# Closing steps with attention and the second MLP product ahead of the turn, and both space tiles' softmax in one step

**Trace summary.** How to read it: one execution, slowest core, us unless ns; L and a number is a source line. 1 busy time by engine, 2 the same in 40 slices (tenths; PEclk the granted TensorE clock), 3 DMA queues, 4 the chain that set the end, 5 groups by cost and what they waited for, 6 DMA issues and landing times.

```text
span 2090.1 us, 59648 instructions
## 1 busy us (share of the span) xinstructions
PE 1839.4 (88%) x22080; PEld 1603.2 (77%) x22080; DVE 1235.0 (59%) x2536; ACT 1261.5 (60%) x3142; POOL 754.0 (36%) x1373
## 2 busy tenths in 40 slices
PE   6697899999788789999978889999987987999987
PEld 3576688888777678888877768888877766888976
DVE  5655666675535566667535556667663556666652
ACT  2454577777445467678644447777763545777753
POOL 4565232232336422333224632323232652323220
PEclk8899999999889999999989999999998999999998
DMA  4132100000023200000003320000001323000000
GB/s 116 41 81 73 35 13 10 9 5 18 19 71 84 65 25 9 10 13 1 24 20 87 78 65 9 13 10 9 5 23 42 92 72 91 13 10 24 28 9 16
DMA packets 82782, 75.25 MB, mean 36 GB/s; under 512 B 21072, under 2 KB 73304, under 8 KB 82520
## 3 DMA queue, kind: packets, MB, share of 16 engines
q1 hardware_dynamic: 82520, 71.65, 12.9%
HBM read 18.13 MB, written 3.15 MB: 10 GB/s over the span
## 4 chain that ended last, share of the span: by engine, by line
PE 49%; DVE 23%; issue 12%; POOL 7%; ACT 4%; SPq 2%; DMA 2%; DVEq 1%; POOLq 0%; ACTq 0%
PE ps L718 13%; PE ps L700 10%; PE ps L706 5%; PE ps L600 4%; DVE p L913 4%; DVE mx L902 4%; POOL kbd L1235 4%; PE ps L550 3%; DVE h L886 3%; PE ps L662 3%; DVE sm L921 3%; PE ps L569 2%; POOL rstd L1226 2%; PE ps L635 2%; PE ps L556 2%
## 5 line engine op out<-in xcount | busy, mean ns | idle before, releaser
L1235 POOL TENSOR_SCALAR kbd<-k,mask 128x256 f32<-128x256 f32 (+1 forms) x1024 | 442.0, 452 | 277.6 <-ACT q L1063 277.0
L886 DVE TENSOR_TENSOR h<-h,ps 128x384 f32<-128x384 f32 (+1 forms) x192 | 105.9, 552 | 432.2 <-PE ps L718 342.6
L718 PE MATMUL ps<-w,gt 128*128 128x192 f32 x1536 | 275.2, 338 | 12.5 <-ACT ot_all L1103 11.8
L1087 ACT ACTIVATE p<-p 128x768 f32<-128x768 f32 x192 | 162.0, 844 | 195.8 <-DVE p L913 193.8
L718 PEld LDWEIGHTS ps<-w,gt 128*128 128x128 f32 x1536 | 256.3, 196 | 19.3 <-ACT ot_all L1103 12.7
L1226 POOL TENSOR_TENSOR rstd_t<-ve_t,mhalf 128x2 f32<-128x2 f32 x64 | 44.9, 702 | 586.3 <-DVE ve_t L857 586.3
L700 PEld LDWEIGHTS ps<-x,w 128*128 128x128 f32 x1536 | 196.4, 210 | 52.0 <-ACT x L1047 29.6
L921 DVE TENSOR_REDUCE sm<-p 128x12 f32<-128x768 f32 (+1 forms) x192 | 182.2, 949 | 88.4 <-ACT p L1087 88.1
L600 PE MATMUL ps<-kbd,q 64*32 64x128 f32 (+1 forms) x4608 | 203.9, 322 | 33.8 <-DVE p L913 33.7
L700 PE MATMUL ps<-x,w 128*128 128x128 f32 x1536 | 208.7, 298 | 26.9 <-ACT x L1047 26.6
L1121 ACT ACT_TABLE_LOAD x63 | 80.8, 1283 | 247.8 <-PE ps L706 247.8
(11 more groups left out here) (98 smaller groups left out, 3522.4 us busy)
## 6 DMA issues: line engine op xcount, KB each, us to landing
ptt<-p SPq DMA_DIRECT2D x256, 96.0 KB
ostage<-ot_all SPq DMA_DIRECT2D x64, 192.0 KB, 2.6
stage<-xt_all SPq DMA_DIRECT2D x64, 128.0 KB, 2.1
stage<-xt_all SPq DMA_DIRECT2D x128, 32.0 KB, 1.9
h<-in_x SPq DMA_DIRECT2D x8, 384.0 KB, 6.7
xt_all<-in_x SPq DMA_DIRECT2D x1, 3072.0 KB, 13.3
out<-h SPq DMA_DIRECT2D x16, 192.0 KB, 2.0
w<-in_L_conv_W SPq DMA_DIRECT2D x4, 576.0 KB
```

What stands on the lines that cost most here:

```text
L718: mm = pe.matmul(bank(O0, t * D, (t + 1) * D), gt[g.u][:, m, t * P:(t + 1) * P], w2[:, m, :], start=(m == 0), stop=(m == MT - 1))
L886: dve.tensor_tensor(rows(g), rows(g), src.rearrange("p (t d) -> p t d", t=GT), ALU.add)\
L1087: act.activation(pr[g.u][t][:, :], pr[g.u][t][:, :], ACT.Exp).then_inc(exp_done, inc)
L1235: ins = pool.tensor_scalar(kb[:, j, :], k[:, :], mask[:, j:j + 1], 0.0, ALU.mult, ALU.add)
```

**Timings so far.**

| what | value |
|---|---|
| time, median of 3 | 2094.92 us |
| time of the profiled execution | 2092.16 us |
| its span | 2090.1 us |
| TensorE (PE) busy | 1839.4 us, 88% |
| VectorE (DVE) busy | 1235.0 us, 59% |
| ScalarE (ACT) busy | 1261.5 us, 60% |
| GpSimd (POOL) busy | 754.0 us, 36% |
| mean granted TensorE clock | 0.948 of full speed |
| chain that ended last, by engine | PE 49%, DVE 23%, issue 12%, POOL 7%, ACT 4% |
| a space step of layer 2, from 1026.9 us | 20.9 us, clock 1.00 |
| the two closing steps after it | 25.0 us at clock 0.86, 24.7 us at 0.79 |
| the step after them | 17.2 us, clock 0.80 |

**Reference program.**

```python
def block(h, p):
    x = _layer_norm(h, lts, ltb)
    h = h + _axial_attn(x, wq_t, wk_t, wv_t, wo_t, bot, 'time')    # over the 32 times of a place
    x = _layer_norm(h, lss, lsb)
    h = h + _axial_attn(x, wq_s, wk_s, wv_s, wo_s, bos, 'space')   # over the 64 places of a time
    x = _layer_norm(h, l2s, l2b)
    ff = jax.nn.gelu(x @ w1 + bb1) @ w2 + bb2                      # 192 -> 768 -> 192
    return (h + ff, None)
# _axial_attn, 12 heads of 16 channels:
w = softmax(einsum(q, k) * 16 ** -0.5, axis=-1)
a = einsum(w, v)
return a @ Wo + bo
```

**Change tried.** On VectorE the row sum and normalising multiply of a space group's second tile move from the next step to the end of the step that takes its scores, and the maximum and subtraction of that tile move ahead of them (in steps with the MLP even ahead of the first tile's row sum). ScalarE takes both exponentials ahead of the GELU in steps with the MLP. In the closing steps the rest of the space attention and the down product stand ahead of the layer-norm turns and the MLP's first product. In the steps without the MLP the value product of the next group moves forward, and in step 17 the last time group's output and the turn of the weights stand behind the query and key products. On the DMA queue the staging of the out projection's input is issued before the time weights are set apart. No instruction is added or taken away, and the loops over layers and steps stay as they are.

```diff
--- before.py
+++ after.py
@@ -136,6 +136,11 @@
         self.now_t, self.now_s = (self.of(self.now, kind) for kind in "ts")
         self.old_t, self.old_s = (self.of(self.old, kind) for kind in "ts")
         self.old2_t = self.of(self.old2, "t")
+
+        soon = not self.mlp and not (self.new_s and self.new.c >= 2)
+        beside = self.new and not self.new.apart
+        self.closing = self.mlp and not self.now_s
+        self.v_soon, self.v_late = beside and soon, beside and not soon
 
     @staticmethod
     def of(g, kind):
@@ -454,10 +459,10 @@
             def step(s):
                 if s.next and s.next.kind == "t":
                     stage_time(s.next)
+                if s.coming:
+                    stage_space(s.coming)
                 if s.old_t:
                     set_apart(s.old)
-                if s.coming:
-                    stage_space(s.coming)
                 load_next_layer(s)
 
             stage_time(Group(0, "t", 0, 0))
@@ -720,15 +725,11 @@
                 mm.then_inc(w2_mm, 1)
 
             def step(s):
-                early = s.old2_t and s.old_s
-                late = s.new and not s.new.apart
                 if s.mlp:
                     out_projection_space(s.mlp)
                 if s.prev_proj:
                     turn_space(s.prev_proj)
-                if early:
-                    weights_v_time(s.old2)
-                if s.old_s:
+                if s.old_s and s.mlp:
                     turn_weights(s.old, 0, s.end_row)
                 if s.new:
                     qk_main(s.new)
@@ -739,41 +740,51 @@
                         v_tail(s.new)
                 if s.proj and not s.mlp:
                     out_projection_time(s.proj)
+                if s.old_s and not s.mlp:
+
+                    weights_v_time(s.old2)
+                    turn_weights(s.old, 0, None)
                 if s.now_s:
                     scores_space(s.now, 0)
                 if s.now_t:
                     scores_time(s.now)
+                if s.v_soon:
+                    v_main(s.new, True)
+                    v_tail(s.new)
                 if s.old_s:
                     weights_v_space(s.old, 0)
-                if s.old2_t and not early:
+                if s.old2_t and not s.old_s:
                     weights_v_time(s.old2)
                 if s.proj and s.mlp:
                     out_projection_time(s.proj)
+                if s.closing:
+                    if s.old_s:
+                        turn_weights(s.old, 1, None)
+                        weights_v_space(s.old, 1)
+                    mlp_down(s.down, s.old2_t)
                 for g in s.opening[:1]:
                     turn_opening(g, Y1)
                 if s.mlp:
                     turn_mlp(s.mlp)
                 if s.mlp and s.end:
                     turn_end(s.end, s.new)
-                if s.old_s:
+                if s.old_s and not s.closing:
                     turn_weights(s.old, 1, None)
-                if s.now_s and s.mlp:
+                if s.now_s:
                     scores_space(s.now, 1)
                 if s.mlp:
                     mlp_main(s.mlp, s.proj, s.prev_proj, s.new, s.end)
-                if late:
+                if s.v_late:
                     v_main(s.new, not s.mlp)
                 if s.mlp:
                     mlp_tail(s.mlp, range(4))
-                if late:
+                if s.v_late:
                     v_tail(s.new)
                 if s.mlp:
                     mlp_tail(s.mlp, range(4, MT))
-                if s.now_s and not s.mlp:
-                    scores_space(s.now, 1)
-                if s.old_s:
+                if s.old_s and not s.closing:
                     weights_v_space(s.old, 1)
-                if s.down:
+                if s.down and not s.closing:
                     mlp_down(s.down, s.old2_t)
                 if s.end and not s.mlp:
                     turn_end_alone(s.end)
@@ -964,9 +975,6 @@
                     normalise("t", s.end)
                 if s.mlp:
                     normalise("2", s.mlp)
-                if s.old_s:
-                    sum_inverse(s.old, 1, 1, rs_s[1])
-                    normal_space(s.old, 1)
                 if s.old_t:
                     turn_time(s.old)
                 if s.proj and not s.mlp:
@@ -977,6 +985,8 @@
                 if s.proj and s.mlp:
                     residual("t", s.proj)
                     stats("s", s.proj)
+                if s.now_s and s.mlp:
+                    max_sub(s.now, 1, 1)
                 if s.proj:
                     normalise("s", s.proj)
                 if s.now_t:
@@ -984,7 +994,10 @@
                 if s.now_s:
                     sum_inverse(s.now, 0, 1, rs_s[0])
                     normal_space(s.now, 0)
-                    max_sub(s.now, 1, 1)
+                    if not s.mlp:
+                        max_sub(s.now, 1, 1)
+                    sum_inverse(s.now, 1, 1, rs_s[1])
+                    normal_space(s.now, 1)
 
 
             stats("t", Group(INIT, "s", 0, 0, 2))
@@ -1124,38 +1137,43 @@
                 ins.then_inc(gelu_done, 1)
 
             def step(s):
-                early = s.old2_t and s.old_s
                 if s.prev_proj:
                     ln_copy("s", s.prev_proj)
-                if early:
-                    out_copy_time(s.old2)
-                if s.old_s:
+                if s.old_s and s.mlp:
                     weights_copy(s.old, 0)
                 if s.new:
                     qk_copy(s.new)
-                    if s.new.apart:
-                        v_copy(s.new)
+                if s.old_s and not s.mlp:
+                    out_copy_time(s.old2)
+                    weights_copy(s.old, 0)
+                if s.new and (s.new.apart or s.v_soon):
+                    v_copy(s.new)
                 if s.old_s:
                     out_copy_space(s.old, 0)
                 if s.now_t:
                     exp(s.now, 0, 2)
-                if s.old2_t and not early:
+                if s.old2_t and not s.old_s:
                     out_copy_time(s.old2)
+                if s.old_s and s.closing:
+                    weights_copy(s.old, 1)
+                    out_copy_space(s.old, 1)
                 if s.mlp:
                     ln_copy("2", s.mlp)
-                if s.old_s:
-                    weights_copy(s.old, 1)
                 if s.mlp and s.end:
                     ln_copy_time(s.end, X0)
+                if s.old_s and not s.closing:
+                    weights_copy(s.old, 1)
                 if s.now_s:
                     exp(s.now, 0, 1)
+                if s.now_s and s.mlp:
+                    exp(s.now, 1, 1)
                 if s.mlp:
                     gelu(s.mlp)
-                if s.old_s:
+                if s.old_s and not s.closing:
                     out_copy_space(s.old, 1)
-                if s.new and not s.new.apart:
+                if s.v_late:
                     v_copy(s.new)
-                if s.now_s:
+                if s.now_s and not s.mlp:
                     exp(s.now, 1, 1)
                 if s.end and not s.mlp:
                     ln_copy_time(s.end, Y0)
```

**Outcome.** Run time went down by 3.1%.

| | before | after |
|---|---|---|
| time, median of 4 runs | 2096.6 us | 2032.9 us |
| ratio, 95% interval | | 0.9692, 0.9659 to 0.9724 |
| time of the profiled execution | 2092.2 us | 2037.4 us |
| TensorE not busy (span less busy) | 250.7 us | 214.5 us |
| TensorE busy, the same 22080 matmuls | 1839.4 us | 1821.1 us |

The account below looks back on a forecast made before the run. The prediction took TensorE as nearly full in the space steps, waiting only for VectorE. From 2095 us it took 84 us (softmax) and 24 us (closing steps), the rest near zero: 1987 us, range 1955 to 2040.

Parts of the forecast that it names:

- the softmax term: Space steps with the MLP: finishing the second tile's softmax one step earlier saves 1.5 us a step, 84 us in all.
- the term for the closing steps: Two closing steps of each layer: down product fills the layer-norm copy wait; 24 us gained over four layers.
- a term put at nothing: The earlier value product and the swapped staging of the out projection's input: claimed to come out near zero.
- The 2.05 us of waits: One space step: TensorE idle 0.87 us before the turn of the weights and 1.18 us before the second scores.
- The second step's forecast gain of 6 us: Second closing step of a layer, 24.7 us long: down product moved into the copy wait saves about 6 us.
- The prediction's slow case: In the space steps ScalarE becomes the limit, delaying each by 2 us; about 2115 us; chance of slower 0.06.

**Why the prediction was right in direction and range, and where its sum was off.**

The kernel went from 2096.6 to 2032.9 us; the forecast was 1987 us, with a range of 1955 to 2040 us. The time lies in the range, near its upper end: the gain forecast was 108 us, the one measured 64 us. That it lies in the range is in part luck: the softmax term was 36 us too high, the term for the closing steps had the wrong sign, and some 15 us came from a term put at nothing. Without the moves behind that last term the kernel took 2050.9 us, outside the range.

**The main cause of the gain.** It is the softmax: with the second space tile's row sum and normalising multiply taken out of the stretch between the MLP's layer norm and the new tile's maxima, TensorE no longer waits for VectorE in the space steps. The kernel with this part alone took 2056.2 us, ratio 0.9771 to the kernel before, some 48 us of the 64. In the trace the idle time before the turn of the weights and the second scores (0.87 and 1.18 us in the step looked at) is zero in every step from 20 to 31 of the first three layers. A step there without the time out projection has TensorE busy for 18.62 us of 18.62. The prediction named this mechanism and its place, and that held.

**The failed step: "1.5 us times 14 steps times 4 layers: 84 us".** The mechanism was right and the term mis-sized; it measured 48 us. The 2.05 us of waits were read from a step near the layer's end. There the time out projection has ended; in the steps up to 28 it still stands in front of the layer-norm turn, and its 1.57 us of TensorE work cover most of VectorE's row sum and multiply. So only 0.3 to 1.0 us was lost a step (0.47 in most), and 1.4 to 2.2 us in steps 29 to 31. In the second layer, steps 20 to 28 gave 4.3 us together and steps 29 to 31 gave 8.1 us, of which 5.7 us are these waits; in step 30 the matmuls behind them also ran slower in the kernel before, at a mean granted clock of 0.71 (timeline, TensorE; the same 24 matmuls take 2.95 us at full clock):

```profile
1015.67 3.98 PE L700 MATMUL ps<-x,w 128*128 128x128 f32 x24
```

Steps 18 and 19, counted among the 14, gave nothing: in the second layer they went from 42.1 to 42.9 us. The 1.5 us was also above the long stretch's own mean idle, 15.5 us over 13.5 steps or 1.15 us, on the ground that its busy time held slow-clock work. Of those 15.5 us only 9.1 were the two waits; 3.3 us stood at the return of the inner loop over the steps, and 2.7 us in front of an out projection in step 18. Both remain in the changed kernel. The second is 2.95 us there. At the loop's return the out projection waits 0.95 and 2.02 us for nothing the profile shows (timeline, TensorE, of the changed kernel):

```profile
851.70 0.59 PE L667 MATMUL ps<-wo_s,os 97*128 97x192 f32 x2 [0.95 <-issue]
854.30 2.08 PE L667 MATMUL ps<-wo_s,os 96*128 96x192 f32 x6 [2.02 <-issue]
```

The Trainium skill, "Runtime: NRT & Kernel Launch", section "Instruction fetch mechanics", says that a taken branch out of the fetched pages stalls on the fetch of its target. The place of this wait suits that; no run here took the loop away.

**The failed step: the closing steps, 24 us of gain.** Putting the down product into the wait for the layer-norm copy gave a loss. Alone, this part made the kernel 0.3% slower (2104.4 us, interval 0.05% to 0.6%), and with it taken out of the changed kernel the time fell from 2032.9 to 2023.0 us. The prediction saw that the copy would move behind the down product and that the out projection would wait for the GELU, and put this at little gain; in the changed kernel the first closing step (step 32) took 28.2 us, against 22.2 us without the closing order. It did not see that the rest of the space attention, pulled ahead too, would wait for a copy that ScalarE makes only behind the new time group's exponential (2.85 us), and that the down product would then run at a lower clock (6.17 us for 4.17 us of work, with a granted clock of 0.50 in its first half). The second step's forecast gain of 6 us fell as well: with the order kept in that step alone the kernel gained nothing (ratio 0.9644, against 0.9628 without any), and steps 32 to 35 of the second layer took 72.3 us instead of 71.2, as the next query product waited 3.63 us for ScalarE's copy of the values.

**The failed step: "the earlier value product and the swapped staging come out near zero".** With both put back the changed kernel took 2050.9 us (ratio 0.9765 against 0.9692), so they are worth about 15 us; with the value product alone put back, 2041.4 us (0.9750). The value product's copy frees the banks that the next query product needs, and that wait of up to 1.5 us a step stood on the path in steps 13 to 16. Moving the product forward took 6.7 us out of these four steps of the second layer, and step 17 gave 5.0 of them back, as its out projection then waited 4.19 us for ScalarE's layer-norm copy. The staging removes a wait of the time out projection for its input, 3.65 us once in the second layer; what it adds to the kernel's time by itself is not resolved.

**The rival that did not come.** The prediction's slow case was ScalarE as the limit in the space steps. It became none: two exponentials ahead of the GELU still left ScalarE 0.47 us idle before the GELU's table load, and TensorE had no idle time. In the closing steps ScalarE's order did become the limit. The time given for this rival, about 2115 us, does not follow from its terms: 2 us in 14 steps of 4 layers are 112 us, which with the softmax gain lost and the closing gain kept would make some 2183 us.

**What stays open.** The parts, taken by differences of ratios, are -48 us (softmax), +13 us (closing order, in the changed kernel) and -15 us (value product and staging): together -50 of -64 us. The other 14 us are not assigned. Left for them are the order within step 17, which was not run by itself, the parts' action on each other, and the uncertainty of the ratios, 7 to 8 us each. Part of the value product's gain may not be its own: in the three profiles that have the new softmax without it, the first layer's steps up to 3 end 4.6 to 6.3 us later than in the changed kernel, yet in the kernel before, also without it, they end at the same 108.2 us.

**What to carry to other kernels.**

Before a wait seen in one step is multiplied by the number of steps, look at one step of each kind: work that another stage puts in front of the wait may cover it in most of them, here 1.57 us of a wait of about 2. Moving work into a wait pays only if what then follows is not itself waiting for the same engine: the down product had been covering the GELU and the value copy at the end of the step, and moved ahead it uncovered both. A product whose PSUM bank is read by a copy can come earlier, where the next user of the bank is on the path; but sum over all the steps, since here one step gave back 5.0 of the 6.7 us that four had gained.

**What the runs showed of the hardware that was not expected.**

TensorE's busy time for the same 22080 matmuls was 1839.4, 1821.1 and, without the closing order, 1809.6 us, at mean granted clocks of 0.948, 0.959 and 0.962. Waits can cost more than their own length: the down product took 6.17 us behind waits of 0.99 and 2.85 us, at a granted clock of 0.50 (1.2 GHz) in its first half, and 4.17 us in the space steps at the full 2.4 GHz. The first closing step had a mean clock of 0.86. It does not follow that fewer waits always raise the mean: the kernel with the softmax part alone had a clock of 0.945 in its profile, no higher than before, and TensorE busy for 1839.6 us.
